# Window-attention block: the preparations ahead of the first tile in another order, and the second tile's norm moved among the guards

**Trace summary.** How to read it: one execution, slowest core, us unless ns; L and a number is a source line. 1 busy time by engine, 2 the same in 40 slices (tenths; PEclk the granted TensorE clock), 3 DMA queues, 4 the chain that set the end, 5 groups by cost and what they waited for, 6 DMA issues and landing times.

```text
span 1341.0 us, 38426 instructions; the slowest of 8 cores (1334.5 to 1341.0 us)
## 1 busy us (share of the span) xinstructions
PE 1100.5 (82%) x16908; PEld 539.5 (40%) x16954; DVE 997.3 (74%) x1447; ACT 787.0 (59%) x1218; POOL 264.2 (20%) x135
## 2 busy tenths in 40 slices
PE   1477998989899989898989898989898989358863
PEld 1234353535353535353534444444444444123321
DVE  5235778787887878787878787878787878586742
ACT  0243747575757565757576666666666766235664
POOL 0201303131312113131313131313131310100000
PEclk9778999999999999999999999999999999778996
DMA  3000000101001010101010101010101000369896
GB/s 87 1 3 28 10 29 8 44 20 38 30 34 34 34 33 35 33 35 33 35 33 34 34 32 35 19 49 6 61 3 65 3 34 3 106 149 191 261 272 156
DMA packets 47753, 72.06 MB, mean 54 GB/s; under 512 B 8924, under 2 KB 43364, under 8 KB 43620
## 3 DMA queue, kind: packets, MB, share of 16 engines
q1 hardware_dynamic: 43900, 52.67, 14.7%
q10 hardware_dynamic: 3688, 16.93, 3.1%
HBM read 34.84 MB, written 33.62 MB: 51 GB/s over the span
## 4 chain that ended last, share of the span: by engine, by line
DVE 42%; PE 36%; ACT 6%; issue 5%; SPq 5%; DMA 2%; ACTq 1%; POOL 1%; another core or an unknown queue 1%; DVEq 0%; POOLq 0%
DVE mx L1108 11%; DVE f L1126 9%; DVE rows_in L1126 9%; PE ps L619 7%; PE ps L692 4%; SPq L366 4%; PE ps L480 3%; PE ps L598 3%; PE ps L634 3%; PE ps L585 2%; PE ps L705 2%; ACT rows_in L837 2%; PE ps L553 2%; DVE rstd_rows L1093 2%; DVE z L1226 2%
## 5 line engine op out<-in xcount | busy, mean ns | idle before, releaser
L405 POOL TENSOR_TENSOR rstd<-var,half_neg 128x32 f32<-128x32 f32 x32 | 201.2, 6288 | 860.0 <-DVE var L1087 860.0
L898 ACT ACTIVATE rows_in<-ps 128x512 f32<-128x512 f32 x256 | 132.2, 603 | 149.4 <-PE ps L598 149.3
L1108 DVE TENSOR_REDUCE mx<-ps 128x8 bf16<-128x512 f32 x256 | 161.4, 682 | 66.0 <-PE ps L559 66.0
L947 ACT ACTIVATE rows_in<-ps,hidden 128x512 f32<-128x512 f32 x256 | 156.7, 687 | 83.9 <-PE ps L692 83.9
L837 ACT ACTIVATE rows_in<-ps,vecs,qmask 128x512 f32<-128x512 f32 x128 | 99.5, 777 | 128.8 <-PE ps L522 128.0
L1126 DVE SCALAR_TENSOR_TENSOR f<-x,channels,f 128x1024 f32<-128x1024 f32 x128 | 162.9, 1280 | 12.3 <-ACT f L921 4.9
L1126 DVE SCALAR_TENSOR_TENSOR rows_in<-rows_in,channels 128x1024 f32<-128x1024 f32 x128 | 163.9, 1280 | 8.3 <-issue 0.2
L692 PE MATMUL ps<-z,w 64*128 64x512 f32 x512 | 137.6, 648 | 26.1 <-DVE mx L1108 17.3
L619 PE MATMUL ps<-rows_in,v 128*64 128x64 f32 x4096 | 133.5, 223 | 7.7 <-DVE z L1226 6.2
L619 PEld LDWEIGHTS ps<-rows_in,v 128*64 128x64 f32 x4096 | 125.1, 138 | 34.5 <-issue 30.5
L1226 DVE STREAM_TRANSPOSE z<-ps 128x1024 f32<-128x1024 f32 x64 | 79.6, 1244 | 65.2 <-PE ps L619 65.2
(11 more groups left out here) (193 smaller groups left out, 1517.3 us busy)
## 6 DMA issues: line engine op xcount, KB each, us to landing
rows_out<-in_x SPq DMA_DIRECT2D x16, 1024.0 KB, 5.3
out<-rows_out SPq DMA_DIRECT2D x56, 192.0 KB
rows_in<-y_scratch SPq DMA_DIRECT2D x10, 1024.0 KB, 10.7
y_scratch<-f ACTq DMA_DIRECT2D x8, 1024.0 KB, 4.4
y_scratch<-rows_in ACTq DMA_DIRECT2D x7, 1024.0 KB, 4.1
rows_in<-y_scratch SPq DMA_DIRECT2D x3, 896.0 KB, 12.8
rows_in<-y_scratch SPq DMA_DIRECT2D x3, 768.0 KB, 15.5
max_rows<-mx_t SPq DMA_DIRECT2D x128, 4.0 KB, 1.7
```

Of the source, the lines that this page charges most:

```text
L405: return tt(rstd[:], var[:], half_neg[:], ALU.pow).then_inc(S[signal], 1)
L898: actf(prob[:, o % 2, b, :], ps[:, s_bank + b, :], ACT.Exp).then_inc(S["exp_done"], 1)
L947: actf(hid[:, k % 2, j, :], ps[:, f_banks[j], :], ACT.Gelu, bias=b_1[:, j // 2:j // 2 + 1]).then_inc(S["gelu_done"], 1)
L1108: V.tensor_reduce(mx[:].rearrange("p (a c) -> p a c", c=32)[:, 2 * (j % 2):2 * (j % 2) + 2, c0:c0 + 4], ps[:, guard_bank(k, j // 2) + j % ...
```

**Starting point.**

| what | value |
|---|---|
| median of 3 runs | 1343.65 us (1342.61 to 1343.89) |
| the profiled execution: its time, its span | 1342.78 us, 1341.0 us |
| spans of the eight cores | 1334.5 to 1341.0 us |
| PE, DVE, ACT, POOL busy | 82%, 74%, 59%, 20% of the span |
| the chain that ended last | DVE 42%, PE 36%, ACT 6%, issue 5%, SPq 5% |
| busy tenths of PE in the first four of 40 slices (33.5 us each) | 1, 4, 7, 7 |
| busy tenths of DVE in the same slices | 5, 2, 3, 5 |

**Task.**

```python
def layer0(x, ...):                       # x: (8, 64, 256, 256)
    xn = layernorm(x over channels) * g1 + b1
    win = 8x8 windows of xn               # 64 tokens of 64 channels
    q, k, v = split(win @ qkv_w + qkv_b)  # 4 heads of 16
    attn = softmax(q @ k.T / 4 + relative_position_bias)
    x = x + (attn @ v) @ proj_w + proj_b
    xn = layernorm(x) * g2 + b2
    ffn = gelu(xn @ ffn_w1 + ffn_b1) @ ffn_w2 + ffn_w2_b
    return x + ffn + (depthwise3x3(x) + dw_b)

def layer1(x, ...):
    lf = tanh(batchnorm(mean(x) @ conv_w.T))        # one 3x3 filter for each of 8 groups
    low = filter3x3(x, lf, reflect) * (inside_all + 1) - inside_all * mean(x)
    return low * lamb_l + x * (lamb_h + 1)
```

**Patch.** The same values are prepared, in another order and partly on another engine:

- The two packs with the weights have a semaphore of their own. VectorE clears three small buffers, scales the weights (`gain_w`, `gain_1`) and builds the averaging matrices, and then signals TensorE. The rest of the clearing and the small constants stand in `set_up_rest`, between the first tile's variance and the turning of its result, and in `set_up_scores`, behind the first tile's norm.
- TensorE folds the weights, in banks 4 and 5, and centres the first tile behind that, without waiting for `ready`. The rest of the folding (`fold_bias`) is behind the first variances; `ready` is awaited ahead of the first projection.
- GpSimd fills `v`, 12,288 elements on 64 partitions in four instructions; before, VectorE did.
- The table of the position bias: ScalarE issues the eight strips, SyncE the eight transfers for one half and a ninth that copies that half to the other. The `heads` pack and the second tile's input are issued behind them.
- The second tile's input is centred around the last guard and the turn of the maxima, squared by ScalarE around `copy_max(0)`, and its variance and root are made behind the first tile's row maxima; before, all that was among the rounds of tile 0.

```diff
+        def load_bias_table(q):
             q.wait_ge(S["strip_loaded"], 16 * WS)
             ...
+            for mr in range(WS):
+                r0 = WS - 1 - mr
+                q.dma_start(bias_t[WS * mr:WS * mr + WS, :, :], strip[:, :, WS * r0:WS * r0 + 64]).then_inc(
+                    S["bias_loaded"], 16)
+            q.wait_ge(S["bias_loaded"], 16 * WS)
+            q.dma_start(bias_t[64:128, :, :], bias_t[0:64, :, :]).then_inc(S["bias_loaded"], 16)
...
         def _(sp):
+            for name in ("shapes", "channels"):
+                sp.dma_start(packs[name][:], a[name]).then_inc(S["weights_loaded"], 16)
+            load_x(0)
+            for name in ("hidden", "groups"):
+                ld(packs[name][:], a[name])
             ld(bn[:, 0:4], a["bn"])
+            load_bias_table(sp)
+            sp.wait_ge(S["x_loaded"], 16)
+            load_x(1)
+            for i in range(8):
+                ...
+                sp.dma_start(packs["heads"][16 * i:16 * i + 16, :], ...).then_inc(S["heads_loaded"], 16)
...
         def _(pool):
+            for s, h in halves():
+                nc.gpsimd.memset(v[h, :, :, 1 - s, :].rearrange("p w j e -> p (w j) e"), 0.0).then_inc(S["pool_prep"], 1)
+                nc.gpsimd.memset(v[h, :, :, s, HD:2 * HD].rearrange("p w j e -> p (w j) e"), 1.0).then_inc(
+                    S["pool_prep"], 1)
+                pool.wait_ge(S["pool_prep"], 4 + 2 * s)
             pool.wait_ge(S["bn_var"], 1)
             nc.gpsimd.tensor_tensor(bn[:, 7:8], bn[:, 6:7], half_neg[0:G * K2, 0:1], ALU.pow).then_inc(S["bn_root"], 1)
-            pool.wait_ge(S["ready"], 1)
...
         def _(pe):
+            def fold_weights():
+                pe.wait_ge(S["dve_prep"], 1)
+                for s, h in halves():
+                    mm(ps[h, 4, 0:3 * C], centre[h, 64 * s:64 * s + 64], gain_w[h, :], start=True, stop=True)
+                    mm(ps[h, 5, 0:HID], centre[h, 64 * s:64 * s + 64], gain_1[h, :], start=True, stop=True)
+                    ...
+            def fold_bias():
+                pe.wait_ge(S["prep_ev"], 1)
+                for s, h in halves():
+                    mm(ps[h, 2, 0:1], raw_p[h, :], vecs[h, 2:3], start=True, stop=True)
+                pe.wait_ge(S["bias_loaded"], 16 * WS)
+                ...                                  # the two transposes of bias_t, now into bank 3
...
                 # in rounds(T)
-                if T == 0:
-                    pe.wait_ge(S["x_loaded"], 2 * 16)
-                    pe.wait_ge(S["q_ready"], 8)
-                    pe.wait_ge(S["v_ready"], 4)
-                    norm_centre("mean1", 1, 0, lambda k: x_chunk(1, k))
-                    norm_centre("mean1", 1, 1, lambda k: x_chunk(1, k))
                 scores(T, 1)
                 ...
                 else:
+                    pe.wait_ge(S["pool_prep"], 6)
+                    pe.wait_ge(S["heads_loaded"], 16 * 8)
                     values(0)
-                    norm_stats(first_norm(1))
+                    spread(0, 1)
                     scores(T, 2)
+                    spread(2, 3)
                     values(1)
-                    spread(0, 1, 2, 3)
...
+            fold_weights()
             pe.wait_ge(S["x_loaded"], 16)
             for pair in range(2):
                 norm_centre("mean1", 0, pair, lambda k: x_chunk(0, k))
             norm_stats(1)
+            fold_bias()
             for k in range(NCH):
                 norm_spread("scale1", 0, k)
+            pe.wait_ge(S["ready"], 1)
             for k in range(NCH):
                 project_qk(0, k)
                 ...
             guard(0, NCH - 1, 0)
+            pe.wait_ge(S["x_loaded"], 2 * 16)
+            pe.wait_ge(S["q_ready"], 8)
+            norm_centre("mean1", 1, 0, lambda k: x_chunk(1, k))
             guard(0, NCH - 1, 1)
             max_turn(0)
+            pe.wait_ge(S["max_copied"], 1)
+            norm_centre("mean1", 1, 1, lambda k: x_chunk(1, k))
+            norm_stats(first_norm(1))
             scores(0, 0)
...
         def _(act):
-            load_bias_table(act)
+            load_bias_strips(act)
-            act.wait_ge(S["ready"], 1)                # was ahead of the first squares
+            act.wait_ge(S["ready"], 1)                # now ahead of take_qk(0, 0)
             for k in range(NCH):
                 take_qk(0, k)
                 take_v(0, k)
+            for k in range(2):
+                square("mean1", 1, k)
+            copy_max(0)
+            for k in range(2, NCH):
+                square("mean1", 1, k)
             residual_input(0)
-            copy_max(0)
...
         def _(dve):
-            ...                                       # clearing of x1, v, max_rows, f, edge_above, x_last, all constants
+            ready_chain(V.memset(rstd3[:].rearrange("p b r -> p (b r)"), 0.0))
+            ready_chain(V.memset(max_rows[:], 0.0))
+            chain(V.memset(pick_max[:], 0.0))
+            dve.wait_ge(S["weights_loaded"], 2 * 16)
+            ready_chain(V.tensor_scalar(gain_w[:], raw_w[:], cols[:, G1:G1 + 1], None, ALU.mult))
+            ready_chain(V.tensor_scalar(gain_1[:], raw_1[:], cols[:, G2:G2 + 1], None, ALU.mult))
+            ...                                       # mean_all, mean_swap, then dve_prep
...
             variance(1)
+            set_up_rest()                             # x1 borders, twice, pick_max, bn, l1c, b_y, acc, b_p, bias_g, ready
             dve.wait_ge(S["rstd_ready"], 1)
             turn_rstd(1, 0)
             for k in range(NCH):
                 apply1(0, k)
+            set_up_scores()                           # f, edge_above, x_last, bias_s
             for k in range(NCH):
                 for j in range(4):
                     row_max(0, k, j)
+            variance(first_norm(1))
...
                 else:
                     normalise(0)
-                    variance(first_norm(1))
                     turn_first()
                     next_z(0, 1, 2, 3)
```

More of the change, by code:

```diff
@@ L226, in bass_window_block @@
         y_dram = nc.dram_tensor("y_scratch", [128, HROWS, IMG], F32, kind="Internal").ap()
-        names = """const_loaded strip_loaded bias_loaded prep_mm prep_ev dve_chain dve_prep bn_root bn_var flush_chain pool_prep ready
+        names = """weights_loaded heads_loaded const_loaded strip_loaded bias_loaded prep_mm prep_ev dve_chain dve_prep bn_root bn_var flush_chain pool_prep ready
             x_loaded ln_mm ln_read squared stats var_ready rstd_ready pow_ready split_step pool_step var_step rstd_rows_in
@@ L256, in bass_window_block, with load_bias_strips @@
         n_const = [0]
-        def load_bias_table(q):
+        def load_bias_strips(q):
             tab = a["rpb_t"]
@@ L281, in load_x @@
                 sp.dma_start(x_ring[t % 2], xv[t]).then_inc(S["x_loaded"], 16)
[L283 to L292, removed]
-            ld(bn[:, 0:4], a["bn"])
+            for name in ("shapes", "channels"):
[3 more added lines that the diff above has]
+                ld(packs[name][:], a[name])
+            ld(bn[:, 0:4], a["bn"])
+            load_bias_table(sp)
+            sp.wait_ge(S["x_loaded"], 16)
+            load_x(1)
+            for i in range(8):
+                h2, s, hp = i // 4, i // 2 % 2, i % 2
+                r0 = 64 * h2 + 32 * hp + 16 * s
+                sp.dma_start(packs["heads"][16 * i:16 * i + 16, :], a["heads"][r0:r0 + 16, :]).then_inc(
+                    S["heads_loaded"], 16)
             def seam_x_rows(t):
@@ L312, in bring_max @@
                                      mx_t[p0:p0 + 16, :]).then_inc(S["max_in"], 16)
-            load_x(1)
             bring_max(0)
@@ L440, in _ @@
             mm = nc.tensor.matmul
[L442 to L461, removed]
+            def fold_weights():
[3 more added lines that the diff above has]
+                    mm(ps[h, 5, 0:HID], centre[h, 64 * s:64 * s + 64], gain_1[h, :], start=True, stop=True)
+                    for k in range(3):
+                        mm(ps[h, 2, k:k + 1], raw_w[h, 64 * k:64 * k + 64], cols[h, B1N:B1N + 1], start=True, stop=True)
+                for k in range(HC):
+                    last = mm(ps[:, 3, k:k + 1], raw_1[0:64, 128 * k:128 * k + 128], cols[0:64, B2N:B2N + 1],
+                              start=True, stop=True)
+                last.then_inc(S["prep_mm"], 1)
@@ new lines, in fold_bias @@
+            def fold_bias():
[3 more added lines that the diff above has]
+                pe.wait_ge(S["bias_loaded"], 16 * WS)
+                for hp in range(2):
+                    last = nc.tensor.transpose(ps[:, 3, 64 * hp:64 * hp + 64],
+                                               bias_t[0:64, 2 * hp:2 * hp + 2, :].rearrange("p h n -> p (h n)"),
+                                               ident[0:64, 0:64])
+                last.then_inc(S["prep_mm"], 1)
@@ L576, in scores @@
                 if o == 0:
+                    if T == 0:
+                        pe.wait_ge(S["dve_prep"], 2)
```

(85 more changed lines are left out.)

**Predicted.** One serial chain ahead of the steady tiles was taken to set the time there. Start 26 us plus rounds 11 less maxima delay 2 gave 35 us: 1343.65 to about 1309 us, range 1299 to 1322.

**After the run.** The edit saved 2.2% of the run time.

| | before | after |
|---|---|---|
| median | 1343.13 us (1341.62 to 1343.89, 4 runs) | 1313.43 us (1312.36 to 1314.01, 4 runs) |
| spans of the eight cores, profiled execution | 1334.5 to 1341.0 us | 1304.7 to 1311.7 us |
| mean of those spans | 1338.2 us | 1308.3 us |

The ratio is 0.9779 with a 95% interval of 0.9762 to 0.9796: 29.7 us faster, where 35 were forecast. The time lies in the range given, 1299 to 1322 us.

The account below looks back on a forecast made before the run.

Parts of the forecast that it names:

- a gain that arrives whole: Whole kernel: the change acts only ahead of the steady tiles, which follow unchanged, so all 35 us gained are on the path.
- VectorE's scaling ends at 6 to 7 us: Start of the chain: without the 6.88 us clearing and much else, VectorE's weight scaling ends there, where it was 27.29.
- From centring to turning nothing is lost: First tile's norm: the stretch took 14.8 us; VectorE's postponed work, about 5 us, hides behind GpSimd's root.
- The microsecond put aside for contention with the root: First tile's norm: GpSimd's root was lengthened by 1 us for contention with VectorE's postponed work.
- The start: Ahead of tile 0: centring begins at about 11.5 us, turning comes at about 27 instead of 53.17, 26 us saved.
- The rounds of tile 0: First scores to first projection: second norm's work done earlier leaves about 15.5 us of 26.6, 11 us saved.
- The centring among the guards: Ahead of the last guard: delays the maxima by about 2 us; the other half hides in a 6.61 us wait.
- The strongest way to the other side: GpSimd's clearing takes say 60 us, turning comes 16 us later, kernel takes about 1351 us; chance of slower 0.02.

**Why the prediction was right, and which of its sizes were off.**

**The cause.** Ahead of the first tile the time is set by one serial chain: scaling of the weights, folding, centring of the input, variances, root, turning. The change took everything out of that chain that the first tile's norm does not need, and the turning of the root came at 31.98 us instead of 53.79, in the mean of the eight cores: 21.8 us. Three parts were undone, one at a time. With the weights scaled last again, behind the set-up and the wait for the position bias, the turning was 10.8 us later; with the centring behind the rest of the set-up again, 7.35 us; with the value buffer filled on VectorE again, 4.2 us.

That these three add up to 22.3 us does not make them separate shares of the 21.8, because they depend on each other: in the kernel before, VectorE waited 2.8 to 3.7 us for the position bias behind its fills, so to take only the fills away could not have moved the scaling. The 21.8 us can be followed along the chain instead. The folding began 15.6 us sooner. With the weights scaled last it began at 23.30 us, so 11.07 us come from scaling them first. The other 4.57 us come with the position bias, for which VectorE then waited until 20.99 us instead of 25.99: the change issues its transfers in another order. How much of this the new order gives without the fills' move to GpSimd was not tested. The last 6.2 us are the stretch from folding to centring, 4.89 us instead of 11.06.

The rest of the gain is the second tile's norm: put back among the rounds it cost 5.15 us by the end of tile 0. Nothing of the gain is lost later. The kernel was 27.3 us ahead when tile 0's residual was done and 29.9 us ahead at the end, in mean.

**Direction, and a gain that arrives whole: right.** The prediction said that only the path ahead of the steady tiles changes and that its gain arrives at the end whole. The steady tiles took 887.6 us before and 886.7 after.

**VectorE's scaling ends at 6 to 7 us: wrong by more than 5 us.** The prediction saw in GpSimd's fills only their own length: harmless unless they last beyond the variances. Their length was no trouble (3.5 us for 4,096 elements and 1.8 for 2,048 on each partition; VectorE took 6.88 for 8,192 and 1.76 for 2,048). But while a fill ran, VectorE's `tensor_scalar` did not get on. The scaling that started at 6.25 us took 3.68 us instead of 0.35 and ended at 9.93, with the fill that ran from 6.27 to 9.78. In the four kernels with these fills the folding began at 12.05 to 12.30 us on every core, though the first scaling began anywhere from 4.24 to 6.09 us: the last fill set it, not the weights. With the fills behind the root the scalings took 0.32, 0.35 and 0.22 us, the folding began at 6.0 us, and the residual of tile 0 was 6.5 us sooner. The Trainium skill says it in SBUF — State Buffer, section "Who interferes with whom": VectorE and GpSimd share one pair of ports, it is held for a whole instruction, and `copy`, `cast` and `tensor_scalar` can ask for it while `tensor_tensor` with two SBUF inputs meets only a GpSimd instruction that reads. The traces agree: a cast of 0.29 us took 3.07 beside a fill and a scaling of 0.29 us took 1.40, while a subtraction of two SBUF tiles kept its 0.42 us. A clearing of 774 elements kept its 0.70 us too. This is why moving 10.4 us of fills off VectorE was worth only 4.4 us at the folding: the three scalings took 6.84 us instead of 0.90, so most of it came back as waiting.

**From centring to turning nothing is lost: right in the sum.** 14.86 us before and after, in mean. Two shifts that the forecast did not name cancelled in it. ScalarE's load of its function table (`ACT_TABLE_LOAD`, 1.28 us) began only behind the first matmuls of the centring in the kernel before (at 40.42 us on the slowest core) and is over by 9.6 us on every core now. And on six of the eight cores the matmuls of the first variances took 1.06 us each, where they took 0.59 to 0.88 in the kernel before; there the turning comes at 32.2 us instead of 31.3. Why was not found. The microsecond put aside for contention with the root was not needed: GpSimd's power took 5.44 us in both kernels, with VectorE idle beside it before and busy for most of it after.

**The start was forecast at 26 us and gave 21.8.** The centring, forecast for 11.5 us, began at 17.12. Of these 5.6 us, 0.6 came back because the stretch to the turning took 14.86 us and not the 15.5 allowed, and 0.6 because the kernel before turned at 53.79 us in the mean of the cores, where the forecast had read 53.17 from the slowest.

**The rounds of tile 0, 11 us forecast to the first projection: 5.8 measured.** The forecast added up TensorE's work to 15.5 us and took the second norm's root to be there in time; 20.8 us passed. The root was there: GpSimd ended it at 70.6 us. But VectorE takes its instructions in order, and the turning of the root stood behind the normalising, which waits for the first round's values until 75.45 us; so the turning came at 78.49 and TensorE waited 3.81 us. With these two calls swapped the wait was 0.16 us and the stretch from the maxima to the end of the tile 4.1 us shorter. The other 1.5 us of the miss were missing from the sum of the work: three rounds of scores and two of values stand in this stretch, where the forecast names two and one. A higher granted clock does not explain the gain in the rounds: with the second norm put back, and the early start kept, they were 0.4 us shorter than in the kernel before.

**The centring among the guards delays the maxima by 2 us: it was 0.6.** From the turning to the transfers of the maxima 27.54 us instead of 26.92. With the second norm put back this stretch took 27.09 us, so the centring itself cost some 0.5. Beside it VectorE was busy with row maxima that it already had (six in 3.68 us without a gap, on the slowest core) and then waited 0.34 us for the last guard: most of the centring filled time in which TensorE would have waited.

**The strongest way to the other side, a fill so slow that it delays the first root, did not occur.** GpSimd would have had to fill at about a fifth of VectorE's rate or less; it filled at the same rate.

By the end of tile 0 the forecast gain was 35 us and the measured one 27.3: 4.2 us were missing at the start, 4.9 in the rounds (6.1 us from the maxima to the end of the tile), and the delay of the maxima was 1.4 us smaller than forecast. The two steps that failed are the scaling, which GpSimd's fills held, and the rounds, where the turning stood behind a wait. That the whole came within 5.3 us of the forecast is in part luck: 2.6 us more were gained behind tile 0, in steady tiles and a rest that the forecast took as unchanged, and their cause is open.

**What to carry to other kernels.**

Ahead of the first tile, list what its first matmul truly needs and issue only that first; clearings and constants fit into the idle time beside a long root or ahead of the first guard. Before moving a fill to an idle engine, look at which instructions of the busy engine run beside it: a fill is free only where it meets none that it holds up, and its place on the timeline matters more than its length. And when work is made ready sooner, check that its consumer does not stand in its own queue behind an unrelated wait; swapping two calls was worth 4 us here.

**What the runs showed of the hardware that was not expected.**

- A GpSimd fill of 3.5 us holds a VectorE `tensor_scalar` or cast until it ends: 0.35 us became 3.68, 0.29 became 3.07, each ending 0.1 to 0.2 us behind the fill. A clearing (0.70 us) and a `tensor_tensor` of two SBUF tiles (0.42 us) were not held, nor was the stream transpose that turns the root (0.71 us) beside the first fill in its later place.
- The granted clock of TensorE is not always 1.00 in the steady tiles, with the same work, in one execution on one core: 68.1 us for a tile at 1.00, 69.7 at 0.98, 71.5 at 0.95. A kernel can gain or lose some 3 us by this over thirteen tiles, which is as much as one of the parts measured here; the milestones of tile 0 vary less: from the maxima to the end of the tile five kernels with the same rounds took 42.25 to 42.49 us.
